# Transposes of probabilities and of the first norm moved from TensorE to DMA, in fp16 halves, in a graph network kernel

## The diff under test

For graphs 0 to 5 the scaled probabilities are split into fp16 halves (high by ScalarE, low by GpSimd), which lie in the tile of scores. A DMA issued by SyncE transposes both halves of a third, 128x1024 fp16, into the tile of probabilities. The values are split likewise, and the product with the values becomes three fp16 matmuls for each head. The probabilities are scaled by 2 to the 14th, which is taken out again as the product is copied. Graphs 6 and 7 keep TensorE for this. For all graphs x1 is split (high by ScalarE, low by VectorE) and both halves are transposed by one DMA of 128x768 fp16. TIMETABLE is rewritten from end to end.

```diff
+TURNED = (0, 1, 2, 3, 4, 5)
+X_TURNED = (0, 1, 2, 3, 4, 5, 6, 7)
+P_SCALE = 2.0 ** 14
...
+            def turn_x1(n):
+
+                sp.wait_ge(x1_lo_ready.sem, x1_lo_ready.at(n, "x1_lo"))
+                if n >= SETS:
+
+                    sp.wait_ge(filled.sem, filled.latest((first(n) - SETS, QK_STEPS[-1]), (n - SETS, "v")))
+                sp.dma_start_transpose(x1T[pair_set(n)][:, :, :, n % PAIR, :].rearrange("p q c n -> p (q c) n"),
+                                       x1_halves(n).rearrange("p q n -> p (q n)"))\
+                  .then_inc(x1_turned[n % SETS], 16)
+
+            def turn(n, k):
+
+                sp.wait_ge(p_lo_ready.sem, p_lo_ready.at(n, f"p_lo{k}"))
+                sp.dma_start_transpose(third_turned(n, k).rearrange("p q h n -> p (q h) n"),
+                                       third_halves(n, k).rearrange("p q n -> p (q n)"))\
+                  .then_inc(probs_turned[n % SETS], 16)
...
+            def o_product_of_halves(n):
+
+                s = n % SETS
+
+                pe.wait_ge(probs_turned[s], turned(n))
+                pe.wait_ge(v_lo_ready.sem, v_lo_ready.at(n, "v_lo"))
+                bank_free(n, "oT")
+                to = bank(n, "oT")
+                for c in range(HC):
+                    for term, (v_half, p_half) in enumerate(((HI, HI), (HI, LO), (LO, HI))):
+                        for g in range(GROUPS):
+                            h = c * GROUPS + g
+                            last = pe.matmul(to[g * D:(g + 1) * D, c * P:(c + 1) * P],
+                                             v_halves[s][:, v_half, h * D:(h + 1) * D],
+                                             third_turned(n, h // HB)[:, p_half, h % HB, :],
+                                             start=(term == 0), stop=(term == TERMS - 1))
+                last.then_inc(filled.sem, 1)
...
@@ probabilities(n, k), ScalarE
-                    act.wait_ge(filled.sem, filled.at(n - SETS, f"pT{k}"))
+                    act.wait_ge(filled.sem, filled.at(n - SETS, "oT"))
...
@@ edge_scores(n, k), VectorE
-                    dve.wait_ge(filled.sem, filled.at(n - SETS, "oT"))
+                    dve.wait_ge(probs_turned[s], turned(n - SETS))
...
+            def x1_hi(n):
+
+                act.wait_ge(x1_ready.sem, x1_ready.at(n, "x1"))
+                act.activation(x1_halves(n)[:, HI, :], x1_of(n), ACT.Copy).then_inc(x1_hi_ready.sem, 1)
...
+                act.activation(v_halves[s][:, HI, :], v[s][:, :], ACT.Copy).then_inc(v_hi_ready.sem, 1)
...
+                act.activation(third_halves(n, k)[:, HI, :], flat(probs[n % SETS][:, third_heads(k), :]), ACT.Copy)\
+                   .then_inc(p_hi_ready.sem, 1)
...
+            def x1_lo(n):
+
+                dve.wait_ge(x1_hi_ready.sem, x1_hi_ready.at(n, "x1_hi"))
+                dve.tensor_tensor(x1_halves(n)[:, LO, :], x1_of(n), x1_halves(n)[:, HI, :], ALU.subtract)\
+                   .then_inc(x1_lo_ready.sem, 1)
...
+            def p_lo(n, k):
+
+                pool.wait_ge(p_hi_ready.sem, p_hi_ready.at(n, f"p_hi{k}"))
+                pool.tensor_tensor(third_halves(n, k)[:, LO, :],
+                                   probs[n % SETS][:, third_heads(k), :].rearrange("p h n -> p (h n)"),
+                                   third_halves(n, k)[:, HI, :], ALU.subtract).then_inc(p_lo_ready.sem, 1)
...
+                pool.tensor_tensor(v_halves[s][:, LO, :], v[s][:, :], v_halves[s][:, HI, :], ALU.subtract)\
+                    .then_inc(v_lo_ready.sem, 1)
```

More of the change, by code:

```diff
@@ L45 @@
[L45 to L59, removed]
@@ new lines @@
+0:load_w3 0:load_w2 0:w_lo0 1:x_hi 0:x_hi 2:m0_0 0:w_hi3 1:first_x_lo 0:first_x_lo 0:w_lo3 0:load_w4 0:load_adj 0:w_hi2
+0:load_w5 0:m0_0 0:m_hi0_0 0:w_lo2 0:m0_1 0:u_first0 1:load_adj 0:load_lin0_rows 2:m_hi0_0 0:w_hi4 0:w_hi5 2:m0_1
+2:m_lo0_0 1:masks 0:w_lo4 0:masks 3:load_adj 0:m_hi0_1 3:masks 0:m0_2 0:m_lo0_0 0:m_lo0_1 2:m0_2 0:m_hi0_2 1:u_first0
+0:m_lo0_2 1:u0 0:u0 0:w_lo5 0:mask0 1:mask0 2:m_hi0_1 1:lin0 2:m_lo0_1 1:side0 0:lin0 2:load_adj 1:lin_bias0 0:load_w9
+0:side0 0:load_rows 1:exp0 2:m_hi0_2 2:m_lo0_2 1:att0 0:exp0 0:lin_bias0 1:ctx0 2:u_first0 0:att0 0:load_w6 0:edge_bias
@@ new lines @@
+1:bn_ctx0 1:aggr_ctx0 3:u_first0 0:ctx0 0:bn_ctx0 2:masks 1:eps0 1:root_ctx0 3:u0 0:w_hi9 1:spread0 0:aggr_ctx0 2:u0
+1:scale0 3:mask0 3:lin0 1:shift_ctx0 0:eps0 0:root_ctx0 2:mask0 1:norm0 1:zT 0:load_w8 0:spread0 3:side0 2:lin0 3:exp0
+0:scale0 0:shift_ctx0 0:norm0 1:relu 0:load_w7 2:side0 3:lin_bias0 2:exp0 0:zT 1:h_hi 0:relu 0:load_w13 0:w_lo9
+2:lin_bias0 3:att0 0:load_w11 2:att0 3:ctx0 0:h_hi 2:ctx0 1:h_lo 3:bn_ctx0 3:load_x 1:lin1 1:load_x 3:aggr_ctx0 0:h_lo
+0:lin1 0:w_hi6 2:bn_ctx0 0:w_lo6 5:load_xT 0:w_hi8 3:root_ctx0 3:eps0 3:spread0 0:load_w14 2:aggr_ctx0 3:scale0
@@ new lines @@
+2:root_ctx0 0:w_hi7 3:shift_ctx0 0:w_lo8 0:w_lo7 3:norm0 2:eps0 2:spread0 0:m1_0 0:load_w12 2:scale0 3:zT 0:m_hi1_0
+2:shift_ctx0 2:norm0 3:relu 3:h_hi 0:m1_1 2:zT 0:m_lo1_0 2:relu 0:m1_2 2:h_hi 1:u_first1 0:u_first1 0:m_hi1_1 3:h_lo
+0:m_hi1_2 0:m_lo1_1 0:m_lo1_2 2:h_lo 3:lin1 2:m1_0 1:lin_bias1 1:u1 0:u1 2:m1_1 0:w_hi11 1:mask1 2:m_hi1_0 2:u_first1
+0:lin_bias1 0:mask1 4:load_xT 3:u_first1 5:x_hi 2:m_lo1_0 1:side1 1:exp1 1:att1 1:ctx1 7:load_xT 2:m1_2 1:bn_ctx1
+5:x_lo 0:w_hi12 0:w_lo11 0:side1 0:exp1 2:m_hi1_1 2:m_lo1_1 2:lin1 4:x_hi 2:m_hi1_2 0:att1 1:edge_bias 3:lin_bias1
@@ new lines @@
+6:load_xT 1:eps1 2:m_lo1_2 1:aggr_ctx1 0:w_lo12 4:x_lo 0:ctx1 0:bn_ctx1 2:u1 0:aggr_ctx1 3:u1 4:m0_0 1:root_ctx1
+0:root_ctx1 7:x_hi 1:spread1 3:mask1 1:scale1 4:load_adj 0:eps1 4:lin0 1:shift_ctx1 0:w_hi13 0:spread1 4:m0_1 2:load_x
+3:side1 2:lin_bias1 4:masks 1:norm1 0:w_lo13 0:scale1 3:edge_bias 1:gain 3:exp1 0:shift_ctx1 5:load_adj 0:load_x
+0:norm1 0:load_w10 4:m_hi0_0 3:att1 2:mask1 0:gain 1:sum 1:bn_sum 4:m_hi0_1 4:m0_2 2:side1 2:exp1 1:aggr_sum 1:var_sum
+0:w_hi10 1:root_sum 7:x_lo 4:m_lo0_0 3:ctx1 4:m_hi0_2 0:sum 5:lin0 4:u_first0 2:att1 4:m_lo0_1 2:ctx1 0:bn_sum
@@ new lines @@
+3:bn_ctx1 4:m_lo0_2 5:masks 6:x_hi 4:lin_bias0 0:aggr_sum 6:x_lo 1:x1 5:u_first0 0:var_sum 2:bn_ctx1 7:load_adj 1:x1_hi
+2:aggr_ctx1 3:aggr_ctx1 3:eps1 4:u0 0:root_sum 4:mask0 5:u0 0:x1 0:x1_hi 2:root_ctx1 6:m0_0 1:x1_lo 5:mask0 1:turn_x
+3:root_ctx1 3:spread1 3:scale1 5:lin_bias0 6:m0_1 4:side0 5:side0 2:eps1 4:exp0 6:m_hi0_0 4:att0 0:x1_lo 5:exp0
+7:u_first0 2:spread1 2:scale1 2:shift_ctx1 4:ctx0 5:att0 2:norm1 6:m_hi0_1 2:edge_bias 3:shift_ctx1 5:ctx0 0:w_lo10
+5:bn_ctx0 4:bn_ctx0 0:turn_x 3:norm1 5:aggr_ctx0 2:gain 4:aggr_ctx0 6:load_adj 6:m_lo0_0 5:eps0 2:sum 4:root_ctx0
@@ new lines @@
+0:w_hi14 6:m0_2 5:root_ctx0 2:bn_sum 2:aggr_sum 5:spread0 0:qk0 4:eps0 0:w_lo14 0:qk_hi0 0:qk1 4:spread0 3:gain
+5:scale0 6:m_lo0_1 6:m_hi0_2 4:scale0 4:load_x 0:qk2 0:qk_lo0 7:masks 4:shift_ctx0 0:qk_hi1 3:sum 5:shift_ctx0 3:bn_sum
+4:norm0 5:norm0 2:var_sum 3:aggr_sum 4:zT 6:m_lo0_2 5:zT 2:root_sum 6:u_first0 6:u0 0:qk_hi2 0:qk_lo1 6:masks 0:qk_lo2
+6:mask0 6:side0 7:u0 2:x1 4:relu 5:relu 1:residual 7:mask0 4:h_hi 1:direct 3:var_sum 1:scores0 2:x1_hi 1:scores1 5:h_hi
+1:probs0 4:h_lo 1:probs1 5:h_lo 7:lin0 7:side0 1:scores2 1:min 6:lin0 1:probs2 0:direct 1:live 7:exp0 7:lin_bias0
@@ new lines @@
+6:exp0 6:lin_bias0 3:root_sum 0:scores0 1:inverse 3:x1 4:m1_0 3:x1_hi 4:m1_1 0:scores1 0:residual 4:m_hi1_0
+1:prob_scale 7:att0 7:ctx0 0:probs0 4:m1_2 0:scores2 7:bn_ctx0 4:m_hi1_1 6:att0 1:p_scale0 2:x1_lo 4:m_lo1_0 6:ctx0
+7:eps0 2:turn_x 1:p_scale1 5:u_first1 1:p_hi0 3:x1_lo 4:u_first1 4:m_hi1_2 2:residual 4:m_lo1_1 1:p_scale2 7:aggr_ctx0
+4:m_lo1_2 5:lin1 0:probs1 6:bn_ctx0 5:u1 7:root_ctx0 0:probs2 7:spread0 5:mask1 6:aggr_ctx0 1:p_lo0 5:side1 6:eps0
+0:inverse 5:lin_bias1 4:u1 7:scale0 4:lin1 7:shift_ctx0 1:p_hi1 3:residual 4:mask1 5:exp1 0:min 4:lin_bias1 6:root_ctx0
@@ new lines @@
+3:turn_x 7:norm0 4:side1 5:att1 0:live 4:exp1 4:att1 2:qk0 5:ctx1 2:qk_hi0 7:zT 0:prob_scale 5:load_x 4:ctx1 5:bn_ctx1
+6:spread0 7:relu 5:aggr_ctx1 1:p_lo1 2:qk1 4:bn_ctx1 6:scale0 4:aggr_ctx1 6:shift_ctx0 4:eps1 0:p_scale0 0:p_hi0
+5:root_ctx1 2:qk_lo0 1:turn_p0 4:root_ctx1 5:eps1 4:spread1 2:qk2 5:spread1 6:norm0 0:p_scale1 4:scale1 2:qk_hi1
+4:shift_ctx1 2:qk_lo1 0:p_lo0 7:h_hi 5:scale1 1:turn_p1 4:norm1 4:gain 2:qk_hi2 6:zT 1:v 5:shift_ctx1 2:qk_lo2 4:sum
+6:relu 7:h_lo 2:direct 2:scores0 2:scores1 1:p_hi2 2:scores2 6:h_hi 6:h_lo 1:v_bias 2:min 5:norm1 2:probs0 0:v 0:p_hi1
@@ new lines @@
+5:gain 6:m1_0 2:probs1 0:p_scale2 0:p_lo1 5:sum 6:m1_1 6:m1_2 5:bn_sum 4:bn_sum 6:m_hi1_0 5:aggr_sum 2:probs2 5:var_sum
+4:aggr_sum 1:p_lo2 0:v_bias 7:u_first1 0:turn_p0 0:p_hi2 6:m_hi1_1 0:turn_p1 0:v_hi 4:var_sum 2:live 6:m_hi1_2
+5:root_sum 2:inverse 0:p_lo2 4:root_sum 6:m_lo1_0 7:load_x 6:u_first1 6:m_lo1_1 1:turn_p2 6:lin1 1:v_hi 5:x1 3:v
+2:prob_scale 0:v_lo 6:m_lo1_2 7:u1 2:p_scale0 5:x1_hi 6:u1 2:p_hi0 4:x1 2:p_scale1 4:x1_hi 3:v_bias 7:mask1 5:x1_lo
+7:lin1 7:side1 6:mask1 6:side1 3:v_hi 7:exp1 6:lin_bias1 4:x1_lo 7:att1 3:direct 0:turn_p2 6:exp1 7:lin_bias1 6:att1
@@ new lines @@
```

(109 more changed lines are left out.)

66 lines of the change are left out of this document (8 added, 58 removed).

## The program it belongs to

```python
# layer l of two, h starts as x
m_left, m_right = h @ W_left[l].T, h @ W_right[l].T
u = upper(h @ m_left.T) + lower(h @ m_right.T)           # over sqrt(384)
attention = exp(u) * adj;  attention /= attention.sum(2)
h = relu(layer_norm(attention @ (h @ W_lin[l].T + b_lin[l])) * a[l] + b[l])
...
x1 = norm(x + h)
q, k, v = x1 @ Wq.T, x1 @ Wk.T, x1 @ Wv.T + bv           # 12 heads of 32
a = softmax(q @ k.T * 384 ** -0.5 + adj)                 # 128 x 128 for each head
out = norm(x1 + (a @ v) @ Wo.T + bo)
```

## Where the time went without the edit

| | |
|---|---|
| time, median of 3 | 190.27 us (189.06 to 190.62) |
| profiled execution, span of the slowest core | 187.5 us (cores 186.1 to 187.5 us) |
| PE busy | 175.0 us, 93% |
| PEld busy | 136.7 us, 73% |
| DVE busy | 146.9 us, 78% |
| ACT busy | 123.9 us, 66% |
| POOL busy | 105.1 us, 56% |
| chain that ended last | PE 81%, DVE 7%, issue 3%, DMA 3% |
| DMA | 13.23 MB; input, weights and output only |

### Its profile

One profiled execution on the slowest core, in us unless ns is written; L12 is line 12 of the kernel. 1 busy time (PEld: TensorE's weight loads), 2 busy tenths in 40 slices (PEclk: granted clock), 3 DMA queues, 4 the chain that ended last, 5 costly groups with the idle time before them and its releaser, 6 DMA issues.

```text
span 187.5 us, 5971 instructions; the slowest of 8 cores (186.1 to 187.5 us)
## 1 busy us (share of the span) xinstructions
PE 175.0 (93%) x2162; PEld 136.7 (73%) x2162; DVE 146.9 (78%) x500; ACT 123.9 (66%) x380; POOL 105.1 (56%) x155
## 2 busy tenths in 40 slices
PE   5979979999999999999999999989999999899980
PEld 5968737597788677986787877757896887667760
DVE  0454838655277859998788989999999998999994
ACT  3556309869548541675599698867858997999610
POOL 3125417604388974774321349857979929536522
PEclk9999999999999999999999999999999999999996
DMA  4999883150680510003000000000000000000143
GB/s 118 248 304 319 152 271 133 35 164 21 130 286 22 117 26 3 0 0 87 2 3 2 3 0 5 0 3 0 3 0 5 5 0 3 0 0 7 45 151 143
DMA packets 7372, 13.23 MB, mean 71 GB/s; under 512 B 944, under 2 KB 5808, under 8 KB 7344
## 3 DMA queue, kind: packets, MB, share of 16 engines
q1 hardware_dynamic: 7344, 12.85, 24.1%
HBM read 11.28 MB, written 1.57 MB: 69 GB/s over the span
## 4 chain that ended last, share of the span: by engine, by line
PE 81%; DVE 7%; issue 3%; DMA 3%; ACT 2%; POOL 1%; SPq 1%; POOLq 0%; DVEq 0%; ACTq 0%
PE psum L465 56%; PE psum L569 6%; PE psum L622 5%; PE psum L558 4%; PE psum L636 3%; DMA input_or_hT<-xT_dram 3%; PE psum L473 3%; DVE scores_or_probsT L966 3%; PE psum L611 3%; ACT input_or_hT L741 1%; DVE sidesT_lo L828 1%; DVE z L946 1%; POOL actT_lo L1081 1%; PE psum L544 1%; DVE bn L952 1%
## 5 line engine op out<-in xcount | busy, mean ns | idle before, releaser
L761 ACT ACTIVATE probs<-scores_or_probsT,minus_max 128x128 f32<-128x128 f32 x96 | 37.2, 391 | 5.6 <-DVE minus_max L966 5.5
L465 PE MATMUL psum<-actT_hi,w_sides_hi 128*128 128x256 f16 (+1 forms) x147 | 39.5, 271 | 1.2 <-POOL actT_lo L1081 1.2
L465 PE MATMUL psum<-actT_hi,w_sides_lo 128*128 128x256 f16 (+1 forms) x147 | 39.5, 270 | 0.0
L465 PE MATMUL psum<-actT_lo,w_sides_hi 128*128 128x256 f16 (+1 forms) x147 | 39.5, 270 | 0.0
L1143 POOL TENSOR_TENSOR probs<-probs,prob_scale 128x512 f32<-128x512 f32 x24 | 24.8, 1051 | 8.7 <-DVE prob_scale L999 8.5
L966 DVE CUSTOM_DVE_ANT_0 scores_or_probsT<-psum,edge_bias 128x128 f32<-128x128 f32 x96 | 21.4, 285 | 2.7 <-PE psum L611 2.4
L680 ACT ACTIVATE sidesT_hi<-psum 128x512 f16<-128x512 f32 x24 | 14.1, 591 | 14.1 <-PE psum L465 14.0
L828 DVE TENSOR_TENSOR sidesT_lo<-psum,sidesT_hi 128x512 f16<-128x512 f32 x24 | 16.1, 681 | 7.3 <-ACT sidesT_hi L680 7.3
L465 PE MATMUL psum<-x1T_hi,w_sides_hi 128*128 128x256 f16 x72 | 19.6, 273 | 0.0
L465 PE MATMUL psum<-x1T_lo,w_sides_hi 128*128 128x256 f16 x72 | 19.6, 273 | 0.0
L465 PE MATMUL psum<-x1T_hi,w_sides_lo 128*128 128x256 f16 x72 | 19.6, 273 | 0.0
(11 more groups left out here) (116 smaller groups left out, 494.9 us busy)
## 6 DMA issues: line engine op xcount, KB each, us to landing
probs<-weights_dram SPq DMA_DIRECT2D x6, 384.0 KB, 16.5
scores_or_probsT<-weights_dram SPq DMA_DIRECT2D x3, 576.0 KB, 8.8
input_or_hT<-xT_dram SPq DMA_DIRECT2D x8, 192.0 KB, 4.6
x_nat<-x_dram SPq DMA_DIRECT2D x8, 192.0 KB, 3.8
adj_both<-adjs_dram SPq DMA_DIRECT2D x8, 128.0 KB, 8.4
row<-rows_dram SPq DMA_DIRECT2D x1, 960.0 KB, 11.2
probs<-weights_dram SPq DMA_DIRECT2D x4, 192.0 KB, 5.2
out_dram<-x SPq DMA_DIRECT2D x4, 192.0 KB, 2.2
```

The source lines that it names most:

```text
L465: last = pe.matmul(to, lhs(lh, t), rhs(rh, t), start=(t == 0 and k == 0), stop=(t == HC - 1 and k == 2))
L761: last = act.activation(probs[s][:, h, :], scores_or_probsT[s][:, h, :], ACT.Exp, bias=minus_max[s][:, h:h + 1], scale=-1.0, accum_out=row ...
```

## On the chip

New time over old: 1.026, so slower.

The change made the kernel slower: the three undisturbed executions took 194.67, 194.94 and 194.96 us, 1.026 times the kernel before (95% interval 1.018 to 1.033), where 184.8 us was forecast. In many executions of these kernels some cores ran at a lower granted clock throughout and the time was 209 us or more; these are left out, and since the profiled execution was one of them, the profile after is read from one of its undisturbed cores, core 5, beside core 5 before.

A forecast was written before the change was run, and what follows sets the result against it. The prediction took TensorE to bound the kernel where the change acts, VectorE close behind. From 190.3 us it took 11 us spared on TensorE and added 5.5 us given back: 184.8 us, range 179 to 191.5 us.

The forecast's parts named there:

- What TensorE is spared: 72 of 96 probability transposes (9.7 us) and all 24 first-norm transposes leave TensorE: 13.3 us modelled, perhaps 11 us real.
- That the product with the values would cost no more in 36 fp16 matmuls a graph: Product with the values: 36 fp16 matmuls a graph replace 12 fp32 ones (6.3 us for eight graphs), taken as no change.
- TensorE bounds the kernel, VectorE is close behind: Where the change acts, in two 20 us stretches: TensorE busy 19.18 and 19.85 us, VectorE 19.72 and 18.71 us.
- I expect it and the longer chain ... to give back about half: Late part: VectorE as next limit and the chain high half, low half, transfer return 5.5 of the 11 us.
- VectorE loses nothing: VectorE is spared no work, so at 95% or more busy it becomes the next limit in the late part.
- GpSimd's 27 us: GpSimd gains 18 subtractions of about 1.2 us and six of v, some 27 us, with 4.4 and 3.8 of 20 free.
- The strongest way to the other side, 195 us: 26 one-queue transfers or GpSimd's low halves come late, products wait at each graph's end: about 195 us; slower by over 1%: 0.17.

## Review

### Why the prediction was wrong

**Main cause.** The 10 us that TensorE was spared came back as 10.3 us of waiting (5.5 us before, 15.8 us after, summed over core 5's waits), and the granted clock fell to 0.5 behind the waits, which cost up to 4.6 us more. With spare matmuls run in the gaps so that the clock stayed at 1.00, the changed kernel took 190.27 us (one execution) instead of 194.9 us, the same as the kernel before; the median span of undisturbed cores went from 191.6 to 188.2 us. Of the 10.3 us, 6.1 us were added between 125 and 165 us, above all from 140 to 150 us, where TensorE waits three times, 5.4 us in all, for the next item of a full VectorE; 2.7 us behind 165 us; and 1.2 us in the first 20 us, where the first real product begins at 10.3 us instead of 6.9 us.

**What TensorE is spared: right.** I forecast about 11 us of real issue time; the matmuls' own time, counted from start to start, fell by 9.7 us. That the product with the values would cost no more in 36 fp16 matmuls a graph was right too: 0.69 us a graph, where the fp32 one took 0.86 us.

**TensorE bounds the kernel, VectorE is close behind: it holds for the kernel before.** With 11 us taken off VectorE there, it took 190.9 and 191.9 us, no less than the unchanged kernel beside it (190.6 to 193.2 us).

**"I expect it and the longer chain ... to give back about half": this step failed.** It has VectorE and the longer chain from probabilities to product return 5.5 of the 11 us, a guess with no row behind it. The waits alone returned 10.3 us, and a term was missing that turns waits into more than their length, the fall of the clock. VectorE had 0.3 and 1.3 us free in two stretches of 20 before. A TensorE that finishes sooner cannot use that time where its next step needs VectorE, and the rows that pointed to it stood in my own text.

**"VectorE loses nothing": right, but it gained work, and that term was left out.** On core 5 its busy time rose from 147.0 to 152.6 us. The low half of x1 now reads SBUF and takes 0.89 us on average (0.55 to 1.29 us), where the one from PSUM took 0.54 us. And VectorE's operations on SBUF last longer beside GpSimd's: `live`, a 128x12 operation of 0.16 us on average before, takes 0.54 us on average after, and 1.12 us at 139.70 us, ending with GpSimd's subtraction beside it. Two norms take 2.36 us at 142.82 us beside a GpSimd that is busy throughout, where the median norm before took 0.47 us. Of the 5.4 us of waits in that stretch an estimate puts some 2.4 us down to such stretching (1.12 - 0.11 + 2.36 - 0.94, with the shortest `live` and two median norms); no run took GpSimd away to show it. The Trainium skill says the same of the two engines (GPSIMD Engine Reference, Specifications): GpSimd's SBUF interfaces are shared with VectorE, with contention for VectorE's instructions in a two-port mode or with two inputs in SBUF. The durations of the low half and of `live`, which have two inputs in SBUF, agree with that.

**GpSimd's 27 us: right in size** (it went from 105.1 to 132.9 us on core 5). What it did to its neighbour, as above, was left out.

**The clock: not foreseen.** I read it as 1.00 in the rows and took it as given. In the changed kernel it is 0.5 on core 5 for 3.4 us after the late start and for 10.2 us from 144.4 us on, behind the first of the three gaps. The Trainium skill (TensorE: Matmul & The Clock Gate, What's actually happening) puts it as "the default state is throttled, and activity releases the throttle"; the runs agree, as spare matmuls whose results nobody reads were enough to keep it.

**The new order of work: passed over.** I costed the operations and treated the rewritten list as neutral. It loads graphs 2 and 3 and two pieces of weights first, so the first product starts 3.4 us later on core 5. With only the start put back, the kernel took 192.05 to 194.88 us, 1.3% above the kernel before in place of 2.6%, with intervals that overlap (1.000 to 1.025 and 1.018 to 1.033).

**The strongest way to the other side, 195 us, had the time by luck and not by its mechanism.** It had the products wait for late transfers or for GpSimd's late low halves. The transfers were not late: a transpose lands 3.3 us after its issue, and of the 15.8 us of waits on core 5 none is listed on one, though a transfer landed 0.4 us before the end of one of 1.7 us. GpSimd's low halves are at most a part, by way of VectorE. With the DMA transposes put into the old order, transfers and what feeds them did set the time: 17.7 us of waits were on transposed probabilities and some 16.5 us on the transposed first norm, and the kernel took 235.9 to 237.4 us. The new order avoids nearly all of that.

**What stays open.** What holds VectorE's queue in the stretch from 140 to 150 us is not settled. With 11 us taken off VectorE in the changed kernel, it took 192.7 to 194.6 us and the three waits stood; just ahead of them VectorE itself waited 1.0 us for GpSimd. With the old start as well, it took 189.5 to 191.9 us, so more than these two hold back the 10 us: the gaps and the half clock were still there. With the norms of two graphs moved behind the scores of another, the three waits shrank from 5.4 to 2.4 us, but a wait of 6.7 us came behind them, some 2.3 us of it on VectorE and 4.3 us on the transfers of the norms, and the kernel took 196.8 to 197.7 us. VectorE's amount of work, its order, and GpSimd ahead of and beside it remain as explanations; no run relieved GpSimd. Nor is the price of the clock sharp: with only the start put back, two cores had 3.4 us of half clock near 140 us and spans of 187.7 and 188.8 us, and four with 10.2 us had spans of 188.3 to 189.9 us (a fifth, with another fall at 26 us, had 193.2 us). That is a difference of about 1 us, and the two had longer waits in place of the slow clock.

### What to carry to other kernels

Work taken off the busiest engine can come back as waiting for the second one: with VectorE at 19.7 of 20 us, taking 10 us off TensorE gained nothing. Before counting on a gain, read the second engine in the windows, add what the change gives it, and ask what its neighbour does to it. And a gap on TensorE can cost more than its length, when the clock falls behind it: here up to 4.6 us. If work is taken off TensorE and the gap can't be closed, spare matmuls in the gap can keep the clock, as they did here.
